# Attention scores in eight 32x64 tiles over four shared banks, and the output projection as two 128x128 products ahead of V

### Which function is being tuned?

```python
x = x.reshape(t * nh * nw, PS * PS, c) + modulator[None]        # windows of 64 tokens
qkv = jnp.einsum('bnc,dc->bnd', x, w_qkv) + b_qkv
q, k, v = jnp.split(qkv, 3, axis=-1)                            # then (B, 4 heads, 64, 16); q * scale
attn = jax.nn.softmax(jnp.einsum('bhnd,bhmd->bhnm', q, k), axis=-1)
out = jnp.einsum('bhnm,bhmd->bhnd', attn, v)
out = jnp.einsum('bnc,dc->bnd', out, w_proj) + b_proj
...
x = x + _L0_conv_ref(_gn(x), ...)
x = x + _L1_conv_ref(_gn(x), W_real, W_imag)
```

### What was edited?

The 16 score products of a tick go to all eight 32x64 tiles, with their results in four banks (256 columns of each), and the transposes write over banks 0 and 1 of the same four. Maximum and subtraction are done in two halves of two banks each. Queries and keys are moved together by ScalarE into one buffer with one bias, and GpSimd's masking adds the rest of the key bias. The output projection is two products with the block-diagonal 128x128 weights in place of eight of 64x64, and stands ahead of V. Transposes come after queries and keys; values and what follows them are one chunk later.

```diff
-        q_sb = sb("q_sb", [P, 4, 2, 2, N])
-        k_sb = sb("k_sb", [P, 2, 2, 2, N])
+        qk_sb = sb("qk_sb", [P, 4, 2, 2, 2, N])
...
-        qk_banks, score_banks = bank("qk_banks", 2), bank("score_banks", 2)
-        turn_bank = [bank(f"turn_bank{i}") for i in range(2)]
+        qk_banks, score_banks = bank("qk_banks", 2), bank("score_banks", 4)
...
             def scores(s, t):
-                wait_item(pe, q_ok, s, -1, NC, t + 1)
-                wait_item(pe, shift_ok, s, -1, NC, t)
-                for pair in range(CH):
-                    for half in range(2):
-                        for g in range(2):
-                            rows = slice(64 * half + 32 * g, 64 * half + 32 * g + 32)
-                            o = 512 * g + P * pair
-                            last = nc.tensor.matmul(score_banks[64 * half:64 * half + 64, o:o + P],
-                                                    q_sb[rows, t % 4, pair % 2, pair // 2, :],
-                                                    k_heads[rows, t % 4, pair % 2, pair // 2].rearrange("p h n -> p (h n)"),
-                                                    start=True, stop=True)
+                wait_item(pe, qk_ok, s, -1, NC, t + 1)
+                wait_item(pe, shift_ok, s, -1, 2 * NC, 2 * t)
+                wait_item(pe, probs_ok, s, -1, NU, UN * (t - 1))
+                for twin in range(UP):
+                    for odd in range(2):
+                        for half in range(2):
+                            for g in range(2):
+                                rows = slice(64 * half + 32 * g, 64 * half + 32 * g + 32)
+                                to, o = 64 * (half ^ odd), 512 * (2 * half + g) + P * twin
+                                last = nc.tensor.matmul(score_banks[to:to + 64, o:o + P],
+                                                        qk_sb[rows, t % 4, odd, 0, twin, :],
+                                                        k_heads[rows, t % 4, odd, twin].rearrange("p h n -> p (h n)"),
+                                                        start=True, stop=True)
...
             def turn(s, t):
-                wait_item(pe, shift_ok, s, -1, NC, t + 1)
+                wait_item(pe, shift_ok, s, -1, 2 * NC, 2 * t + (3 if live(s, -1, t + 1) else 2))
...
-                            last = nc.tensor.transpose(turn_bank[u][:, o:o + P],
+                            o = 512 * u + (2 * twin + g) * P
+                            last = nc.tensor.transpose(score_banks[:, o:o + P],
...
             def project_out(s, c):
                 for i in range(2):
                     tok = heads[:, (s + off) % 2, 2 * r + i].rearrange("p w j -> p (w j)")
-                    for side in range(2):
-                        for half in range(2):
-                            rows, to = slice(64 * half, 64 * half + 64), slice(64 * side, 64 * side + 64)
-                            o = 512 * (half ^ side) + 3 * P + C * i
-                            last = nc.tensor.matmul(qk_banks[to, o:o + C], tok[rows, to], w_out[rows, rows],
-                                                    start=True, stop=True)
+                    last = nc.tensor.matmul(qk_banks[:, 512 * i + 3 * P:512 * i + 4 * P], tok, w_out[:], start=True, stop=True)
...
             def tick(s, c):          # TensorE
                 scores(s, c - 2)
+                project_out(s, c)
+                project_v(s, c)
+                project_qk(s, c)
                 turn(s, c - 3)
-                project_v(s, c)
-                project_out(s, c)
-                project_qk(s, c)
-                values(s, c - 3)
-                if c in (0, 4):
+                values(s, c - 4)
+                if c in (2, 6):
                     width_transform(s, c // 4)
...
-            def move_k(s, t):
+            def move_qk(s, t):       # ScalarE
-                wait_item(act, q_ok, s, -1, NC, t + 1)
-                wait_item(act, kh_ok, s, -1, NC, t - 1)
-                nc.scalar.activation(k_sb[:, t % 2].rearrange("p o w n -> p o (w n)"), halves(P, 2 * P), ACT.Identity,
-                                     bias=b_in[:, 1:2]).then_inc(k_ok, 1)
+                wait_item(act, qk_ps, s, -1, NC, t + 1)
+                wait_item(act, kh_ok, s, -1, NC, t - 3)
+                wait_item(act, score_ps, s, -1, NC, t - 3)
+                nc.scalar.activation(qk_sb[:, t % 4].rearrange("p o i w n -> p o (i w n)"), halves(0, 2 * P), ACT.Identity,
+                                     bias=b_q[:, 0:1]).then_inc(qk_ok, 1)
...
             def tick(s, c):          # ScalarE
+                move_qk(s, c)
+                exponentials(s, c - 3)
+                spread_v(s, c)
+                inverse_sums(s, c - 4)
+                if c in (2, 6):
+                    move_modes(s, c // 4)
                 if c % 2 == 1:
                     square(s, c)
-                exponentials(s, c - 3)
-                spread_v(s, c)
-                move_k(s, c)
-                inverse_sums(s, c - 3)
-                if c in (0, 4):
-                    move_modes(s, c // 4)
...
             def tick(s, c):          # VectorE
-                less_maximum(s, c - 2)
-                move_q(s, c)
+                less_maximum(s, c - 2, 0)
+                normalise(s, c - 5)
+                less_maximum(s, c - 2, 1)
                 residual(s, c)
-                normalise(s, c - 3)
...
                 for h in range(2):   # GpSimd
-                    last = nc.gpsimd.tensor_scalar(k_heads[:, c % 4, :, :, h, :].rearrange("p o w n -> p (o w) n"),
-                                                   k_sb[:, c % 2].rearrange("p o w n -> p (o w) n"), head_mask[:, h:h + 1], 1.0,
-                                                   ALU.mult, ALU.mult)
+                    last = nc.gpsimd.tensor_scalar(k_heads[:, c % 4, :, :, h, :], qk_sb[:, c % 4, :, 1], b_q[:, 1:2],
+                                                   head_mask[:, h:h + 1], ALU.add, ALU.mult)
```

More of the change, by code:

```diff
@@ L342, in pass2 @@
     CONSTS = 8 * 16
-    ZEROED = 5
+    ZEROED = 6
     SET_STEPS = 5
@@ L355, in pass2 @@
         ones_diag = sb("ones_diag", [P, 2, HD])
-        peak = sb("peak", [P, 2, CH * NH])
-        shifted = sb("shifted", [P, 2, 2, CH, 2, N])
-        probs = sb("probs", [P, 2, CH, 2, 2, N])
+        peak = sb("peak", [P, 2, 2, 2, CH])
+        shifted = sb("shifted", [P, 2, 2, 2, 2, 2, N])
+        probs = sb("probs", [P, 2, 2, 2, 2, 2, N])
         log_sum = sb("log_sum", [P, 2, CH, N])
@@ L367, in pass2 @@
         w_v = sb("w_v", [P, P])
-        b_q = sb("b_q", [P, 1])
+        b_q = sb("b_q", [P, 2])
         mod_cur = sb("mod_cur", [P, N])
@@ L381, in pass2 @@
         xt_sum = sem("xt_sum")
-        qk_ps, v_ps, q_ok, k_ok, vd_ok = sem("qk_ps"), sem("v_ps"), sem("q_ok"), sem("k_ok"), sem("vd_ok")
+        qk_ps, v_ps, qk_ok, vd_ok = sem("qk_ps"), sem("v_ps"), sem("qk_ok"), sem("vd_ok")
         kh_ok = sem("kh_ok")
@@ L401, in ended @@
         def ended(c):
-            return (-2, c - 3) if c >= 3 else (-3, c + 5)
+            return (-2, c - 5) if c >= 5 else (-3, c + 3)
         def folding(c):
-            return (-2, c // 2 - 2) if c >= 5 else (-3, c // 2 + 2)
+            return (-2, 0) if c == 7 else (-3, (c + 1) // 2)
         def halves(lo, hi):
@@ L489, in project_qk @@
                     return
-                wait_item(pe, k_ok, s, -1, NC, c)
+                wait_item(pe, xt_sum, s, -1, NG, NG)
+                wait_item(pe, qk_ok, s, -1, NC, c)
                 tok = xt[:, (s - 1) % XT, CH * c:CH * (c + 1), :]
@@ L507, in project_v @@
                 wait_item(pe, vd_ok, s, -1, NC, c)
-                if c == 1:
+                if c == 3:
                     wait_item(pe, y_ok, s, -3, 2, 1)
-                if c == 5:
+                if c == 7:
                     wait_item(pe, y_ok, s, -3, 2, 2)
@@ L537, in turn @@
                     return
-                wait_item(pe, shift_ok, s, -1, NC, t + 1)
+                wait_item(pe, shift_ok, s, -1, 2 * NC, 2 * t + (3 if live(s, -1, t + 1) else 2))
                 for u in range(UN):
                     wait_item(pe, probs_ok, s, -1, NU, UN * t + u - 1)
-                    for j in range(UP):
+                    for twin in range(UP):
                         for g in range(2):
-                            o = (2 * j + g) * P
-                            last = nc.tensor.transpose(turn_bank[u][:, o:o + P],
-                                                       shifted[:, t % 2, g, UP * u + j].rearrange("p h n -> p (h n)"),
+                            o = 512 * u + (2 * twin + g) * P
+                            last = nc.tensor.transpose(score_banks[:, o:o + P],
+                                                       shifted[:, t % 2, u, g, twin].rearrange("p h n -> p (h n)"),
                                                        ident[:])
@@ L556, in values @@
                 wait_item(pe, heads_ok, s, -1, NC, t)
```

(52 more changed lines are left out.)

### Where does the old version spend its time?

One profiled execution on the slowest core, in us unless ns is written; L12 is line 12 of the kernel. 1 busy time (PEld: TensorE's weight loads), 2 busy tenths in 40 slices (PEclk: granted clock), 3 DMA queues, 4 the chain that ended last, 5 costly groups with the idle time before them and its releaser, 6 DMA issues. The chain is left out here.

```text
span 2898.9 us, 147349 instructions; the slowest of 8 cores (2867.0 to 2898.9 us)
## 1 busy us (share of the span) xinstructions
PE 2764.8 (95%) x64006; PEld 2057.9 (71%) x64006; DVE 2141.3 (74%) x2871; ACT 1969.3 (68%) x5092; POOL 1463.6 (50%) x2052
## 2 busy tenths in 40 slices
PE   8997999999999999999999999999999999988875
PEld 1116787877777877788777777877777877867532
DVE  8985777777778777788777777777777877860443
ACT  5655777777777777777777777777777777760200
POOL 0003555666666666666666666666666666650000
PEclk8888889999999999999999999999999999995655
DMA  9992212111111111111122222222222222117499
GB/s 304 338 321 100 79 64 79 64 64 64 64 64 64 64 64 64 64 64 64 64 78 93 93 93 93 93 93 92 93 93 92 93 92 92 49 52 261 156 329 327
DMA packets 68440, 331.09 MB, mean 114 GB/s; under 512 B 26132, under 2 KB 27028, under 8 KB 31448
## 3 DMA queue, kind: packets, MB, share of 16 engines
q1 hardware_dynamic: 67800, 321.66, 31.9%
HBM read 254.26 MB, written 67.37 MB: 111 GB/s over the span
## 5 line engine op out<-in xcount | busy, mean ns | idle before, releaser
L825 POOL TENSOR_SCALAR k_heads<-k_sb,head_mask 128x256 f32<-128x256 f32 x1024 | 477.0, 478 | 906.8 <-ACT k_sb L685 906.8
L650 ACT ACTIVATE probs<-turn_bank 128x512 f32<-128x512 f32 x1024 | 557.2, 595 | 199.9 <-PE turn_bank L545 187.7
L737 DVE TENSOR_REDUCE peak<-score_banks 128x16 f32<-128x1024 f32 x512 | 622.4, 1216 | 24.9 <-PE score_banks L529 24.1
L741 DVE TENSOR_TENSOR shifted<-score_banks,peak 128x1024 f32<-128x1024 f32 x512 | 626.9, 1224 | 17.5
L529 PEld LDWEIGHTS score_banks<-k_heads,q_sb 32*64 32x64 f32 x16384 | 448.9, 133 | 195.9 <-issue 194.8
L529 PE MATMUL score_banks<-k_heads,q_sb 32*64 32x128 f32 x16384 | 576.6, 276 | 6.0 <-DVE shifted L741 3.2
L676 ACT ACTIVATE v_diag<-yv_bank 64x128 f32<-64x128 f32 x2048 | 554.3, 271 | 26.4 <-PE yv_bank L514 8.4
L545 PE MATMUL turn_bank<-ident,shifted 128*128 128x128 f32 x4096 | 564.9, 281 | 0.0
L545 PEld LDWEIGHTS turn_bank<-ident,shifted 128*128 128x128 f32 x4096 | 442.7, 141 | 89.3 <-issue 89.2
L780 DVE TENSOR_TENSOR xs<-qk_banks,xs 128x256 f32<-128x256 f32 x512 | 217.4, 425 | 314.4 <-ACT k_sb L685 271.8
L859 POOL TENSOR_TENSOR shared<-shared,mod_cur 128x512 f32<-128x512 f32 x256 | 325.4, 1272 | 231.5 <-DVE sum_sq L805 231.5
(11 more groups left out here) (120 smaller groups left out, 2572.8 us busy)
## 6 DMA issues: line engine op xcount, KB each, us to landing
p_x<-in_x SPq DMA_DIRECT2D x64, 1024.0 KB, 7.1
shared<-in_x_t SPq DMA_DIRECT2D x64, 1024.0 KB, 5.0
xs<-in_x SPq DMA_DIRECT2D x64, 1024.0 KB, 5.1
x<-xs SPq DMA_DIRECT2D x28, 1024.0 KB, 4.4
shared<-x SPq DMA_DIRECT2D x16, 1024.0 KB, 17.1
out<-xs SPq DMA_DIRECT2D x16, 1024.0 KB, 18.4
out<-shared SPq DMA_DIRECT2D x16, 1024.0 KB, 18.6
xs<-x SPq DMA_DIRECT2D x12, 1024.0 KB, 16.5
```

Of the source, the lines that this page charges most:

```text
L650: nc.scalar.activation(probs[:, t % 2, UP * u:UP * u + UP].rearrange("p a g h n -> p (a g h n)"), turn_bank[u][:], ACT.Exp)\
L737: nc.vector.tensor_reduce(peak[:, t % 2, :], rows, axis=AX.X, op=ALU.max).then_inc(peak_ok, 1)
L741: nc.vector.tensor_tensor(shifted[:, t % 2].rearrange("p g w h n -> p (g w h) n"), rows, peak[:, t % 2, :].unsqueeze(2).to_broadcast([P, C ...
L825: last = nc.gpsimd.tensor_scalar(k_heads[:, c % 4, :, :, h, :].rearrange("p o w n -> p (o w) n"), k_sb[:, c % 2].rearrange("p o w n -> p ( ...
```

### How fast was the old version?

| what | value |
|---|---|
| time, median of 3 | 2889.43 us (2884.98 to 2889.82) |
| profiled execution, its own time | 2900.72 us |
| its span, slowest core (core 3) | 2898.9 us, mean granted clock 0.928 |
| spans of all cores | 2867.0 to 2898.9 us |
| TensorE matmul busy | 2764.8 us (95%) |
| VectorE / ScalarE / GpSimd busy | 2141.3 (74%) / 1969.3 (68%) / 1463.6 us (50%) |
| row maximum, subtraction (VectorE, 1024 elements) | 1216, 1224 ns, x512 each |
| residual, normalise (VectorE, 256 elements) | 425 ns each, x512 each |
| move of the queries (VectorE), of the keys (ScalarE), 256 elements | 475, 476 ns, x512 each |
| exponentials (ScalarE, 512 elements) | 595 ns, x1024 |

### Did it help?

New time over old: 1.0489, so slower.

| what | before | after |
|---|---|---|
| time, median of 4 runs each | 2889.62 us | 3031.61 us (3027.17 to 3040.77) |
| ratio, 95% interval | | 1.0489 (1.047 to 1.0508) |
| profiled execution, its own time / its span (core 3) | 2900.72 / 2898.9 us | 3031.42 / 3029.6 us |
| mean granted clock, core 3 | 0.928 | 0.949 |
| TensorE / VectorE / ScalarE / GpSimd busy | 95 / 74 / 68 / 50% | 91 / 66 / 68 / 51% |

The account below looks back on a forecast made before the run. The prediction took TensorE to bound the attention stage's 512 ticks. Saving net 0.25 us a tick, about 130 us, and giving back 25 us for shared banks, it summed 2889 - 130 + 25 = about 2785 us, range 2735 to 2890.

Parts of the forecast that it names:

- the sum for a plain tick of TensorE: Attention stage, 512 ticks of 4.34 us: scores, output projection and transposes together save net 0.25 us a tick, about 130 us.
- TensorE sets the pace: Attention stage: TensorE is busy all 41.00 us of the full-clock stretch, VectorE and ScalarE about four fifths.
- The scores in 0.52 us: Score products on TensorE: twice the tiles take them from 1.03 to 0.52 us, 16 ns a record, removing 0.51.
- The output projection adds 0.26, about 0.07 less because it shares V's tile form: Output projection on TensorE: from 0.28 us to 0.54 as four records of V's size, less about 0.07 beside V.
- Transposes standing apart from V give 0.07 back: Transposes on TensorE: no longer next to V, they lose the 0.07 us a tick gained by the output projection.
- Shared banks: the transposes wait for VectorE, 25 us back: Transposes wait for VectorE's first half, until about 2.1 us of the tick; 0.05 us a tick given back, 25 us.
- The stated way to the slower side: Scores: if only two of four same-partition bank writes go at once, they keep 1.03 us; about 3020 us; slower, chance 0.20.

### Why was the prediction wrong?

The forecast was 2785 us, with 2735 to 2890 as its range; the kernel took 3031.61, 4.9% or 142 us more than before. Two steps failed: the sum for a plain tick of TensorE (one without the width transform), which promised 0.25 us and gave nothing, and a wait that the prediction had no term for.

**The main cause of the slowdown: the width transform waits for ScalarE.** The transform is a product for layer 1 that TensorE runs in two ticks of the eight of a strip. It shares a bank with V and may start only when ScalarE has spread the V of the same tick. The change put the transposes behind queries and keys, and ScalarE's exponentials, with the spread of V behind them, so came later in the tick; the transform stayed at the tick's end. TensorE now starts it 1.40 us after the start of the group before it instead of 0.43, 0.10 us after ScalarE's last spread. These ticks went from 4.79 to 5.77 us by the medians, 0.98 x 2 x 64 = 125 us, and from 4.98 to 5.78 by the means, 103 us. With the transform alone moved ahead of V, where it waits for the spread of the tick before, these ticks took 4.92 us (mean 4.98, as before the change) and the kernel 2933.95 us (1.0209 of before, 1.0123 to 1.0295 against 1.0489): some 81 us of the 142 came back, and 110 us where the same move was made with the small output projection. The prediction put this wait at nothing, without a reason: it summed TensorE's plain tick and did not follow the wait of the group that occurs twice a strip. The rest of the slowdown is some 28 us that the plain tick lost in its mean (4.40 to 4.47, pauses) and about 10 us that these sums leave open.

**"TensorE sets the pace."** Right for the plain tick, before and after. With the transform moved ahead of V and VectorE's row maximum of the first half left out, VectorE's way from scores to transposes was 0.73 us shorter and the plain tick stayed at 4.35.

**"The scores in 0.52 us", from twice as many tiles.** Right in kind, mis-sized: 0.63 from 1.03 us, with 20 ns a record instead of 16. That is 0.40 saved, not 0.51.

**"The output projection adds 0.26, about 0.07 less because it shares V's tile form."** The first half is exact, 0.28 to 0.54 us. The discount doesn't exist: V takes 0.54 us behind the output projection of its own form, as it did behind the transposes, which have that form too; 64x64 products follow it in both kernels.

**"Transposes standing apart from V give 0.07 back."** Nothing came back: the transposes cost 0.10 more, 1.03 instead of 0.93 us, with values in another tile form behind them; and queries and keys, which now have V in front and the transposes behind them, cost 0.06 more. Together: forecast -0.51 + 0.19 + 0.07 = -0.25 us a tick, measured -0.40 + 0.26 + 0.10 + 0.06 = 0 within the rounding of the rows. The plain tick is 4.35 us by the median in both kernels, so the expected 130 us never came.

Changes of tile form between neighbours account for the small terms. Before, four pairs of neighbours in a plain tick differ in form, after five. Putting the projection back to small products (six) changed its 0.54 us to 0.39 and not to 0.28, and V behind it to 0.64: the tick fell only to 4.31. The Trainium skill says in TensorEngine Tiling (Array Packing), Key Properties, that changing the tiling mode, not just the tile, drains the engine. The rows agree with a price at each change: the transposes take 0.93 us with a group of the same form behind them and 1.02 to 1.03 with another, and that within one kernel, the one with the transform ahead of V, in its two kinds of tick; there the output projection takes 0.54 and 0.64 us in the same way. The rows show the price alone; that the drain is its cause is inferred.

**"Shared banks: the transposes wait for VectorE, 25 us back."** The estimate of the time was good, half a reduction 686 ns and half a subtraction 692, and ScalarE's joint move of queries and keys took 0.21 us more (476 to 689 ns), near the 0.25 said. But nothing was lost by it in the plain tick: with the maximum left out, VectorE's first half was through 0.82 us before the transposes started, and they still started 2.31 us after the scores. That VectorE ended just 0.09 us before the transposes in the change was a coincidence.

**The stated way to the slower side**, that writing to the same partitions in four banks would keep the scores at 1.03 us, gave about 3020 us. That is close to the outcome, by luck: the scores took 0.63 us. The 3020 is 2889 + 512 x 0.26 alone, with nothing in it for the shared banks that it also named.

**What stays open.** With the transform ahead of V the kernel is still 2% above the one before. By the medians, 17 us are the transform's own tick (4.92 against 4.79). The rest lies in pauses in the middle of TensorE's stream that the profile puts on "issue", and in the clock of single cores. With the small projection the mean plain tick was 0.25 us above its median, before it was 0.05, though TensorE runs the same 64006 records. The traces say what the pauses go with: of the 1393 of 0.3 us or more in the seven kernels (600 to 2000 us, eight cores, waits of the transform not counted), 1356 ended 2.1 to 2.75 us after a transfer of the instruction queue (q8 in the profile) had started, while this holds for 9 to 23% of the groups of values that follow without a pause. So TensorE most likely waits there for its next instructions. No run changed that, and why these waits grow with the order of the groups stays open.

### What carries over to other kernels?

When engines meet every tick, a group that moves in one engine's list moves all that depends on it in the others' lists, and all that stands behind that. Follow each wait on a shared bank, also those of groups that run in two ticks of eight. Price a TensorE group by its neighbours, from the start of one to the start of the next, and count the changes of tile form before and after. When a wait ends just as an engine gets there, shorten it alone before calling it the bound.

### What did the hardware show that was not expected?

- Eight 32x64 tiles in place of four speed 16 float32 products up by 1.03 / 0.63 = 1.6, not 2. The group had 128x128 transposes behind it before and a 128x128 product after.
- Changes of tile form around a small group can cost most of what it saves: the output projection was 0.28 us beside other 64x64 products, 0.39 us between two groups of other forms, and the V behind it went from 0.54 to 0.64. Of the 0.26 us that small products save, 0.21 were gone.
- Pauses on issue in the middle of TensorE's stream, most of 0.3 to 2.2 us, occur in all kernels here, and 97% of them end 2.1 to 2.75 us after the start of an instruction transfer. Their sum does not follow from the number of instructions: the kernel before and the one with small products at the new place both have 64006 product records, and mean plain ticks of 4.40 and 4.56 us.
- Beside a pause the clock can fall too. With the small products at the new place the granted clock fell from 1.00 to 0.50 (1.2 GHz) 38 times on the eight cores between 600 and 2000 us, in the change as it was once, in the kernel before twice, each time beside a pause of TensorE of more than 1 us.
- GpSimd's masking of the keys took 554 ns with an added bias and 478 without, for the same 256 elements a partition.
